# Two adapter layers: layer 1 of a pair of tiles behind each second window instead of spread over two

## The diff under test

In TensorE's program, `lora_h`, both `base` and both `adapted` of a pair now follow each odd window, and nothing of layer 1 stands between an even window and the odd one behind it. VectorE and ScalarE do `own_h`, `split_h` and `split_b` of the pair behind the odd window, then `split_own` of the next pair, and VectorE then takes both tiles. `split_own(0)` stands at the end of window 1's steps. GpSimd fetches two tiles of B, deals A for the next pair and then stores both tiles.

```diff
@@ gpsimd
-            for v in range(NA):
-                if v > LAG and v % 2 == 1:
-                    store(v - LAG - 1)
-                    store(v - LAG)
-                if v >= LAG and v % 2 == 0:
-                    lora_b_in(v - LAG + 2)
-                    lora_b_in(v - LAG + 3)
-                    if v <= NA - 2:
-                        deal_a((v - LAG) // 2 + 1)
+            for g in range(PAIRS - 1):
+                lora_b_in(2 * g + 2)
+                lora_b_in(2 * g + 3)
+                deal_a(g + 1)
+                store(2 * g)
+                store(2 * g + 1)
@@ scalar
-                    if v >= LAG and v % 2 == 0:
-                        split_own((v - LAG) // 2)
...
-                if v >= LAG and v % 2 == 0:
-                    split_h((v - LAG) // 2)
-                    split_b(v - LAG)
-                    split_b(v - LAG + 1)
-            split_own(PAIRS - 1)
+                    split_own(0)
+                if v > LAG and v % 2 == 1:
+                    g = (v - LAG - 1) // 2
+                    split_h(g)
+                    split_b(2 * g)
+                    split_b(2 * g + 1)
+                    split_own(g + 1)
@@ tensor
-                if v == LAG:
+                if v == LAG + 1:
                     pe.wait_ge(w1_lo_ready, 2)
-                if v >= LAG and v % 2 == 0:
-                    if v == LAG:
-                        base(0)
-                    lora_h((v - LAG) // 2)
-                    if v > LAG:
-                        base(v - LAG)
                 if v > LAG and v % 2 == 1:
-                    adapted(v - LAG - 1)
-                    base(v - LAG)
-                    adapted(v - LAG)
+                    g = (v - LAG - 1) // 2
+                    lora_h(g)
+                    base(2 * g)
+                    base(2 * g + 1)
+                    adapted(2 * g)
+                    adapted(2 * g + 1)
@@ vector
-                if v >= LAG and v % 2 == 0:
-                    split_own((v - LAG) // 2)
...
+                    split_own(0)
...
-                if v >= LAG and v % 2 == 0:
-                    own_h((v - LAG) // 2)
-                    split_h((v - LAG) // 2)
-                    split_b(v - LAG)
-                    split_b(v - LAG + 1)
-                if v == NA - 1:
-                    split_own(PAIRS - 1)
                 if v > LAG and v % 2 == 1:
-                    take_out(v - LAG - 1)
-                    take_out(v - LAG)
+                    g = (v - LAG - 1) // 2
+                    own_h(g)
+                    split_h(g)
+                    split_b(2 * g)
+                    split_b(2 * g + 1)
+                    split_own(g + 1)
+                    take_out(2 * g)
+                    take_out(2 * g + 1)
```

## The program it belongs to

```python
def _L0_cond_ref(x, adapter_ids, weight):          # 16 matrices of 512 x 512
    w = weight[adapter_ids]
    return jnp.einsum('bsi,boi->bso', x, w)

def _L1_cond_ref(x, adapter_mapping, W, b, lora_As, lora_Bs):
    base_out = jnp.einsum('bti,oi->bto', x, W) + b
    A = lora_As[adapter_mapping]                   # 32 slots of 512 x 16
    Bm = lora_Bs[adapter_mapping]                  # 32 slots of 16 x 512
    lora_h = jnp.einsum('bti,bir->btr', x, A)
    lora_out = jnp.einsum('btr,bro->bto', lora_h, Bm)
    return base_out + lora_out * 2.0
x = x + _L0_cond_ref(x, itok_B_0_15, L0_cond_weight)
x = x + _L1_cond_ref(x, itok_B_0_23, L1_cond_W, L1_cond_b, L1_cond_lora_As, L1_cond_lora_Bs)
```

## Where the time went without the edit

| what | before |
|---|---|
| median of 3 runs | 154.23 us (154.18 to 154.35) |
| the profiled execution, its own time | 154.19 us |
| span of its profile | 152.2 us |
| TensorE products busy | 146.1 us, 96% of the span |
| VectorE busy | 77.8 us, 51% |
| GpSimd busy | 58.1 us, 38% |
| ScalarE busy | 45.5 us, 30% |
| share of TensorE in the chain that ended last | 93% |
| TensorE idle in the table of waits | 1.2, 0.6 and 0.3 us, each once |
| TensorE clock granted | 0.995 of full |

### Profiler output for the unedited kernel

The page is one execution under the profiler, slowest core; times in us unless marked ns, Lnnn a source line. Parts: engine busy times, 40 slices in busy tenths (PEclk is TensorE's granted clock), DMA queues, the critical chain, the costliest instruction groups (busy, mean ns, idle before and its releaser), DMA issues.

```text
span 152.2 us, 2892 instructions
## 1 busy us (share of the span) xinstructions
PE 146.1 (96%) x948; PEld 132.7 (87%) x948; DVE 77.8 (51%) x175; ACT 45.5 (30%) x108; POOL 58.1 (38%) x100
## 2 busy tenths in 40 slices
PE   6999899999999999999999999999999999999990
PEld 5689789999898999989898999999899989898760
DVE  2653612549277367433751673557255525656831
ACT  3077811732046115130533153013201320314300
POOL 3000004400871394038603891487239025940400
PEclk9999999999999999999999999999999999999997
DMA  4999999959993858183918383848025001400322
GB/s 90 383 393 378 390 399 415 411 193 339 422 413 88 325 166 318 23 318 100 356 53 310 112 352 72 319 130 354 2 99 177 4 34 65 178 1 4 138 69 69
DMA packets 9534, 32.20 MB, mean 212 GB/s; under 512 B 1264, under 2 KB 2608, under 8 KB 7472
## 3 DMA queue, kind: packets, MB, share of 16 engines
q1 hardware_dynamic: 6640, 23.82, 42.5%
q0 software_dynamic: 2400, 7.87, 14.1%
q10 hardware_dynamic: 480, 0.33, 0.7%
HBM read 27.82 MB, written 4.19 MB: 210 GB/s over the span
## 4 chain that ended last, share of the span: by engine, by line
PE 93%; DVE 3%; ACT 1%; issue 1%; ACTq 0%
PE PA L488 45%; PE PB L501 8%; PE PB L502 8%; PE PB L503 8%; PE PB L512 4%; PE PA L428 4%; PE PB L421 4%; PE PB L521 2%; PE PB L520 2%; PE PB L468 1%; DVE o_tok L703 1%; PE PB L428 1%; PE PA L502 1%; PE PA L503 1%; PE PA L501 1%
## 5 line engine op out<-in xcount | busy, mean ns | idle before, releaser
L488 PE MATMUL PA<-xx,w_raw 128*128 x512 | 71.2, 297 | 0.6 <-ACT xx L346 0.6
L488 PEld LDWEIGHTS PA<-xx,w_raw 128*128 128x128 f32 x512 | 69.2, 191 | 2.8 <-issue 1.0
L306 POOL DMA_INDIRECT out<-o_tok,rows x14 | 16.1, 1147 | 47.3 <-DVE o_tok L703 46.9
L663 DVE TENSOR_TENSOR xx<-PA,xx 128x256 f32 (+4 forms) x32 | 15.4, 481 | 29.7 <-PE PA L488 29.5
L301 POOL CAST a_parts<-a_slots 128x128 fp32r x64 | 22.7, 399 | 9.3 <-issue 9.3
L501 PE MATMUL PB<-w_hi,own 128*128 128x512 f32 x56 | 22.0, 393 | 0.0
L502 PE MATMUL PB<-w_lo,own 128*128 128x512 f32 x56 | 21.9, 391 | 0.0
L503 PE MATMUL PB<-w_hi,own 128*128 128x512 f32 x56 | 21.8, 389 | 0.0
L291 POOL DMA_INDIRECT b_raw<-lora_b,lora_rows x16 | 17.0, 1061 | 4.6 <-issue 4.6
L703 DVE TENSOR_TENSOR o_tok<-PB,bias_sb 128x512 f32<-128x512 f32 x14 | 9.6, 686 | 14.8 <-PE PB L521 14.7
L368 ACT ACTIVATE h_low<-PB 64x256 f32<-64x256 f32 x8 | 3.0, 381 | 46.7 <-PE PB L512 46.7
(11 more groups left out here) (97 smaller groups left out, 126.2 us busy)
## 6 DMA issues: line engine op xcount, KB each, us to landing
w_raw<-weights SPq DMA_DIRECT2D x15, 1024.0 KB, 6.3
w_raw<-x SPq DMA_DIRECT2D x7, 512.0 KB, 6.9
w_raw<-weights SPq DMA_DIRECT2D x2, 512.0 KB, 7.4
w_raw<-w SPq DMA_DIRECT2D x1, 1024.0 KB, 11.0
w_raw<-lora_a SPq DMA_DIRECT2D x1, 1024.0 KB, 12.8
w_raw<-x SPq DMA_DIRECT2D x2, 256.0 KB, 9.3
bias_sb<-bias SPq DMA_DIRECT2D x1, 256.0 KB, 13.2
b_raw<-lora_b,lora_rows POOLq DMA_INDIRECT x16, 5.8
```

Of the source, the lines that this page charges most:

```text
L306: pool.indirect_dma_start(out, bass.IndirectOffsetOnAxis(ap=rows[:, t:t + 1], axis=0), o_tok[:, t % NO, :], None).then_inc(o_out[t % NO], 16)
L488: mm = pe.matmul(banks(h)[:, ob % 2, 0:n], w_raw[:, slot, c, P * ob:P * ob + P], xx[:, c, bass.ds(at, n)], start=(c == 0), stop=(c == C - 1))
L663: dve.tensor_tensor(xx[:, obs, bass.ds(to, n)], banks(h)[:, :, 0:n], xx[:, obs, bass.ds(at, n)], ALU.add)\
```

## Expected

TensorE, busy for 96% of the span, was taken to bound the kernel. From 154.23 us, a gain of 0.8 and losses of 0.65 gave about 154.05 us, range 153.5 to 154.5.

## On the chip

Slower: a run takes 0.61% more time than it did.

The changed kernel took 154.95 us (median of 9 runs, 154.49 to 156.02) against 154.23 us (9 runs, 153.37 to 154.36): a ratio of 1.0061, with an interval of 1.0039 to 1.0082. It is slower, by 0.7 us going by the medians and by 0.9 us (0.6 to 1.3) going by the ratio.

A forecast was written before the change was run, and what follows sets the result against it.

The forecast's parts named there:

- What goes away is one change of kind per pair: TensorE, 7 pairs: a window is followed by layer 1 once per pair instead of twice, saving 0.11 us each, 0.8 us.
- The wait at the start: Window 3, directly behind window 2, needs VectorE's sum of window 2's first half: starts near 38.6 instead of 38.22, 0.4 us lost.
- The later take at the end: Behind the last B product, two tiles finish 0.45 us apart, so VectorE's second take begins 0.25 us later, and all behind it.
- In between I find no new wait: Between start and end: the A products' chain hides behind two tiles (5.5 us), and two takes end before a window's half.
- the strongest way to the other side: Rival: a window behind a window saves nothing and both waits stay, giving 154.8 us; slower had chance 0.16.

## Afterwards

### Why the prediction was wrong

The main cause of the measured outcome: the new order lets window 3 follow window 2 directly (a window is layer 0's products with one matrix), and window 3 needs a step of VectorE first, the take of window 2's first half (the sum that empties the banks which window 3 writes). That take stands in VectorE's queue behind the split of the first pair's input (1.22 us). TensorE stood idle for 0.49 us, and the stretch from the rest of window 1 to the end of window 3 (72 rows of products) took 12.66 us instead of the 11.92 that it takes unbroken: 0.74 us. With that split moved behind the takes on VectorE, and nothing else changed, the kernel took 154.13 us, no measurable difference from before (ratio 1.0010, interval 0.9993 to 1.0028). With the old order everywhere but in the first pair it took 154.71 us, against 154.02 of before.

The prediction was about 154.05 us, no difference from the 154.23 of before, from a gain of 0.8 and losses of 0.65; 154.95 was measured. Step by step:

- "What goes away is one change of kind per pair", that is, one passage of TensorE from a window to layer 1 and back, priced at about 0.11 us each, 0.8 us in all. This is the step that failed: such a change costs next to nothing here. The evidence was that the first products behind a window have longer rows (A products 1.20 against 1.12 us, a B product 0.48 against 0.39). But such a row only begins earlier, under products that are still in the pipeline; it does not end later. The A products' row behind a window begins at 85.65, 0.25 us before the window's last product ends (85.90), and 1.20 - 0.25 is 0.95; the row behind a tile begins at 140.11, 0.18 us before the tile's last product ends (140.29), and 1.12 - 0.18 is 0.94. The chain of waits (the chain that ended last) counts from end to end, and there the A products take 0.95 us behind a tile and 0.95 or 0.96 behind a window, and two windows in a row 7.14 = 2 x 3.57 us. With four more changes of kind in each of six pairs the period of a pair was 14.47 us, as without them (14.48). The page "TensorE: Matmul & The Clock Gate" of the Trainium skill says under "Step-by-step: what each phase is for" that the drain of one product overlaps the fill of the next; the same 0.95 us in either place agrees. In place of 0.8 us about 0.2 were gained: 0.10 in the first pair, and 0.01 to 0.02 in each of the next six.
- The wait at the start, 0.4 us. Place, cause and sign were right; the size was 0.74. The prediction let window 3 start as soon as the take ended, and counted that delay alone. The chain has 0.24 us between the take's end and window 3's first product, all of it within the idle 0.49. A further 0.26 lies in window 3 itself, which the chain gives 5.46 us instead of 5.20, and all of that in its first row (0.42 us instead of 0.16); probably because nothing is in flight ahead of it to overlap with, which no run isolates. The Trainium skill, page "PSUM — Partial Sum Buffer", section "Engine vs sequencer instructions", calls VectorE's queue strictly first in, first out. The trace agrees: the take ran at 39.05 us behind the split and the copies; without the split ahead of it, it followed the copies at 36.94, while window 2 still had some 1.5 us to go (it ended 5.20 us before window 3, at about 38.5).
- The later take at the end, 0.25 us. Right in kind; the wait for the split A products went from 0.26 to 0.40 us, 0.14. No run tried this wait alone.
- "In between I find no new wait": right. TensorE's only new row in the table of waits is the one at the start.

So 0.74 + 0.14 was lost and about 0.2 gained, which leaves the +0.7 us that is measured from the last rows of window 1 to the end of the span (120.5 us before, 121.2 after) and by the medians alike. With the two losses as forecast and the gain at 0.2, the sum would have been 154.7 us, outside the range of 153.5 to 154.5. The prediction had named that outcome, 154.8 us if the gain failed and both waits stayed, as the strongest way to the other side, but gave slower only a chance of 0.16.

### What to carry to other kernels

Price a change of order on a pipelined engine by the distance between ends, from the chain of waits or from a whole period, and not by the length of one row: a row that looks long behind another kind of work may only have begun sooner. When work that had covered another engine's queue is moved away, list what stands ahead of the now urgent step in that queue, and move the step that nobody is waiting for behind it; here that one line gave back the whole loss. Count for a wait the idle time and also the longer first product behind it (0.26 us here).

### What the runs showed of the hardware

A wait of 0.49 us cost 0.74 us: the window behind it took 5.46 us in the chain instead of 5.20, the same 5.46 in three kernels (the changed one, the one with the new order for the first pair alone, and the one with the A products inside the windows). And interleaving is almost free at this grain: with groups of four A products, 0.47 or 0.48 us a group, cut into the middle of the windows, half a window still took 1.78 us and two halves 3.57, and the period of a pair stayed at 14.47 us.
